# Attention stage: projecting the first value tile in slots 8, 9, 10, 10 and putting all four transposes of x ahead of the transposed maxima

## The diff under test

In the two steps that project values, the fourth quarter of the first tile moves from slot 11 to slot 10, so that slot 10 has two quarters. The transposes of x move from slots 8, 9, 11 and 13 to slots 8, 9, 10 and 11, and in the order of uses of the two banks the fourth one now comes ahead of "m" and not behind it. ScalarE and VectorE follow the same two tables for the copies of x; the bias addition to "v" stays at VectorE's k = 11 and its mask at ScalarE's k = 12.

```diff
@@ uses_of(g, last)
             if g == 1 and not last:
-                u += [f"x{tt}" for tt in range(TT - 1)]
+                u += [f"x{tt}" for tt in range(TT)]
             if g == NG - 1 and not last:
                 u += ["v0"]
             if not last or g < NG - 1:
                 u += ["m"]
-            if g == 1 and not last:
-                u += [f"x{TT - 1}"]
             if g == 0:
                 u += ["v3"]
@@
-        QUARTERS = {"q": (0, 1, 2, 3), "k": (4, 5, 6, 7), "v": (8, 9, 10, 11), "v'": (13, 14, 15, 15)}
-        X_TURNS = (8, 9, 11, 13)
+        QUARTERS = {"q": (0, 1, 2, 3), "k": (4, 5, 6, 7), "v": (8, 9, 10, 10), "v'": (13, 14, 15, 15)}
+        X_TURNS = (8, 9, 10, 11)
         MAX_TURN = 12
```

## The program it belongs to

```python
B, T, D, H = 16, 512, 512, 16                 # as used here, float32
xn = layer_norm(x)                            # per row of 512
q, k, v = xn @ q_w + q_b, xn @ k_w + k_b, xn @ v_w + v_b     # 16 heads of 32
att = softmax(einsum('bnhl,bmhl->bnmh', q, k) + (1 - mask) * -1e6, axis=m)
y = einsum('bnmh,bmhl->bnhl', att, v)
x = x + silu(layer_norm(y) * (1 + scale) + shift) @ out_w + out_b
...                                           # second block: linear attention, 8 heads
```

## Where the time went without the edit

| | |
|---|---|
| median of 3 runs | 2814.29 us (2809.64 to 2818.85) |
| profiled execution | 2816.7 us, span 2814.9 us |
| TensorE busy (PE) | 2676.0 us, 95% |
| VectorE busy (DVE) | 1823.3 us, 65% |
| ScalarE busy (ACT) | 1226.6 us, 44% |
| GpSimd busy (POOL) | 1343.4 us, 48% |
| from 200 to 1500 us (attention): PE, DVE, ACT, POOL busy | 1252.91, 833.72, 696.58, 796.81 us |
| from 1540 to 2800 us (projections): PE, DVE, ACT, POOL busy | 1209.73, 847.93, 432.36, 464.35 us |

### One profiled run, no edit

How to read it: one execution, slowest core, us unless ns; L and a number is a source line. 1 busy time by engine, 2 the same in 40 slices (tenths; PEclk the granted TensorE clock), 3 DMA queues, 4 the chain that set the end, 5 groups by cost and what they waited for, 6 DMA issues and landing times. The chain is left out here.

```text
span 2814.9 us, 43874 instructions
## 1 busy us (share of the span) xinstructions
PE 2676.0 (95%) x13890; PEld 1951.0 (69%) x13890; DVE 1823.3 (65%) x3276; ACT 1226.6 (44%) x2040; POOL 1343.4 (48%) x598
## 2 busy tenths in 40 slices
PE   6999999999999999999999689999999999999997
PEld 3566666656665666666664478888888888888886
DVE  4666666666666665666664666666777667766673
ACT  2455555555555555555555323333333333333332
POOL 0366656566656656665666234334333333333332
PEclk9999999999999999999998799999999999999999
DMA  7556656665666566656653411111111111111100
GB/s 182 124 96 96 101 78 97 99 100 78 97 100 99 79 96 98 95 81 94 95 80 58 147 35 50 49 49 49 49 45 49 45 40 42 41 49 44 39 30 31
DMA packets 114915, 211.44 MB, mean 75 GB/s; under 512 B 12408, under 2 KB 14508, under 8 KB 114876
## 3 DMA queue, kind: packets, MB, share of 16 engines
q1 hardware_dynamic: 78012, 143.81, 22.1%
q10 hardware_dynamic: 36864, 67.13, 17.9%
HBM read 74.87 MB, written 34.18 MB: 39 GB/s over the span
## 5 line engine op out<-in xcount | busy, mean ns | idle before, releaser
L879 DVE TENSOR_REDUCE negmax<-max_bank 128x1 f32<-128x512 f32 x1024 | 681.4, 687 | 311.3 <-PE max_bank L506 309.6
L745 ACT ACTIVATE probs<-exp_bank 128x512 f32<-128x512 f32 x1024 | 587.1, 596 | 530.6 <-PE exp_bank L521 494.5
L284 POOL TENSOR_TENSOR probs_sum<-probs_sum,probs 128x2048 f32<-128x2048 f32 x126 | 580.7, 4609 | 78.9 <-ACT probs L745 74.7
L284 POOL TENSOR_TENSOR probs_sum<-probs 128x2048 f32<-128x2048 f32 x63 | 287.7, 4567 | 571.3 <-ACT probs L745 571.3
L506 PE MATMUL max_bank<-k_stack,q_stack 98*128 98x512 f32 x1024 | 423.0, 417 | 22.7 <-DVE negmax L879 18.3
L521 PE MATMUL exp_bank<-q_stack,k_stack 100*128 100x512 f32 x1024 | 422.6, 424 | 22.4 <-ACT probs L745 21.7
L506 PEld LDWEIGHTS max_bank<-k_stack,q_stack 98*128 98x128 f32 x1024 | 193.7, 191 | 140.5 <-issue 58.8
L521 PEld LDWEIGHTS exp_bank<-q_stack,k_stack 100*128 100x128 f32 x1024 | 193.5, 190 | 128.1 <-ACT probs L745 72.8
L1500 POOL TENSOR_TENSOR sT_lo<-silu,sT_hi 128x512 fp32r<-128x512 f32 x128 | 172.9, 1371 | 176.4 <-DVE sT_hi L1615 176.4
L532 PE MATMUL y_bank<-probs,v_sb 128*32 128x512 f32 x2048 | 251.0, 608 | 0.0
L1281 PE MATMUL b_work<-ident,area 128*128 128x128 f32 x1536 | 192.9, 280 | 24.9 <-DMA b_sums<-sums_scratch 13.2
(11 more groups left out here) (203 smaller groups left out, 5294.8 us busy)
## 6 DMA issues: line engine op xcount, KB each, us to landing
q_stack<-q_stage ACTq DMA_DIRECT2D x128, 256.0 KB
k_stack<-k_stage ACTq DMA_DIRECT2D x128, 256.0 KB
x_sb<-in_x SPq DMA_DIRECT2D x16, 1024.0 KB, 5.7
q_stack<-q_stage SPq DMA_DIRECT2D x64, 256.0 KB
k_stack<-k_stage SPq DMA_DIRECT2D x64, 256.0 KB
yT_scratch<-y_stage SPq DMA_DIRECT2D x64, 256.0 KB
area<-yT_scratch SPq DMA_DIRECT2D x16, 1024.0 KB, 5.2
area<-in_x SPq DMA_DIRECT2D x64, 256.0 KB, 2.8
```

Source lines behind the costliest of these rows:

```text
L284: eng.tensor_tensor(probs_sum[:, :, :], so_far, probs[:, mt, :, :], ALU.add).then_inc(probs_added, 1)
L745: act.activation(probs[:, mt, j, :], exp_bank[k % 2][:, :], ACT.Exp).then_inc(exp_done, 1)
L879: dve.tensor_reduce(negmax[:, m:m + 1], max_bank[m % 2][:, :], AXX, ALU.max, negate=True).then_inc(max_done, 1)
```

## A guess before measuring

TensorE was taken to set the attention stage's pace (busy 1252.9 of 1300 us), so only waits ending on it count. Value steps -17 us and x steps +7 us gave -10 us, 2804 us, range 2795 to 2815 in 8 of 10 cases.

## On the chip

The edit hardly moved the run time (-0.24%).

The changed kernel takes 2808.14 us (median of 20 runs, 2805.06 to 2812.72) against 2815.13 us before (20 runs, 2809.46 to 2822.36): ratio 0.9976, 95% interval 0.9970 to 0.9983, about -7 us. The profiled execution took 2812.55 us with a span of 2810.7 us; it is one of the slowest of its 20.

What follows compares the result with a forecast made beforehand.

Steps and rivals of the forecast that it cites:

- The value steps: Steps g = 0 and g = 3: the second value tile's wait for its bank goes, 31 x 0.55 = -17 us.
- The rival: TensorE in g = 0 and g = 3 waits for ScalarE's value mask instead, regaining 0.25 us each: +7 us, 2821 us.
- The x steps: Steps g = 1: third transpose's new 0.9 us wait more than outweighs the fourth's removed wait, 15 x 0.45 = +7 us.
- The tail of the step behind the weighing: End of g = 1: only the fourth transpose and exp matmuls are left, an estimated 3.0 us.
- The likeliest class: Whole kernel: faster, chance 0.58, against 0.34 within 0.3% and 0.08 slower.

## Afterwards

### Why the prediction was right in its two terms and missed two others

The main cause of the -7 us is the wait that goes in the value steps, the 31 steps g = 0 and g = 3 that project two value tiles each. Before, the second tile's first matmul lost 0.5 us in each of them until VectorE had read the first tile's bank; with that tile finished ahead of the weighing of the values, these steps last 23.99 us in place of 24.49: -15.5 us. Three quarters of it are lost again in the 15 steps g = 1, in which the next row's x is transposed: they grew from 22.81 to 23.57 us (15 x 0.76 = +11.4 us). That makes -4.1 us. The other 3 us are explained by TensorE's granted clock, which in the kernel before falls now and then behind the steps g = 1: filling the waits there took -3.4 us (-0.8 to -5.9) off it. Sum: -15.5 + 11.4 - 3.4 = -7.5 us; measured -7.0 us, ratio 0.9976 (0.9970 to 0.9983). The first two terms are measured step by step; that the change saves the whole of the third is argued below and not shown by a run of its own.

**The value steps, forecast at 31 x 0.55 = -17 us because the wait for the first tile's bank goes: right.** The matmul behind the transposed maxima is followed by the second value tile after 0.31 us, where it took 0.80 us, and the steps are 0.50 us shorter. The rival, that ScalarE's value mask would take the place of the wait and leave only 0.25 us of gain in each, did not come about.

**The x steps, forecast at 15 x 0.45 = +7 us, because the third transpose has to wait 0.9 us for its bank, and part of that is won back by the fourth one's wait that goes: right in cause and nearly in size.** With only the transposes and their order of banks changed, the third transpose waited 0.77 us for the low part of the first tile, which VectorE computes from that bank; the step grew by 0.53 us (15 x 0.53 = +8 us), and the kernel took 2822.22 us, 7 us more than before. Computing that low part ahead of two maxima on VectorE, in the changed kernel, removed the wait and gave 2795.07 us, 13 us less than the changed kernel. So the wait is a matter of VectorE's order and not of ScalarE's load. The tail of the step behind the weighing, estimated at 3.0 us from a step without transposes, took 233.64 - 230.62 = 3.02 us.

**Missed: part of what the value steps gain is lost in the next step (15 x 0.23 = +3.4 us).** The forecast put the effect of the value part on the steps g = 1 at nothing. Yet with the value tile moved and nothing else, g = 1 grew from 22.81 to 23.04 us. In that step VectorE's first normalised tile of x does not end before GpSimd's long addition of probabilities does: in the rows read, the tile took 0.91 us before and 1.17 us after (0.90 to 0.97 and 1.14 to 1.19 us over the batch rows), each time ending 0.29 us behind the addition. The addition began 4.30 us into the step before (672.38 - 668.08) and 4.57 us after the change (214.98 - 210.41): TensorE came sooner, GpSimd did not in full. Cutting the addition to 16 of 512 columns in the changed kernel made the tile 0.54 us, shortened the step by 0.62 us and the kernel by 7 us. The Trainium skill, page "SBUF — State Buffer", section "SBUF: two separate sides", says that VectorE in a two-port mode and GpSimd take one pair of ports in turn, each for a whole instruction. By that rule, if the tile's instruction runs in such a mode, it should have its full time behind the addition; the trace agrees that it is held until the addition ends, but shows 0.29 us behind it, less than the 0.54 us of an undisturbed one (GpSimd's ends are rough in a profile). That the ports are the cause was not isolated here; that the addition is, was.

**Missed: the granted clock (about -3 us).** The forecast priced every matmul as before. Yet with the value tile moved and nothing else the granted clock fell from 1.0 to 0.5 (2.4 to 1.2 GHz) right behind the waits of 0.84 and 0.71 us at the end of g = 1 in 6 of 15 batch rows of one execution, and the kernel took 2811.5 us, 4 us less than before, where its step lengths promised 12.7 us. Six matmuls without use in these waits of each step g = 1 took it to 2799.85 us, and the same six in the kernel before gave -3.4 us (-0.8 to -5.9). In the changed kernel the fourth transpose no longer waits 0.84 us there, and its profile has no fall behind g = 1. That this saves the 3 us is a reading, since only one of its twenty executions was seen in a profile. For it speaks that the changed kernel took 8.3 us more than the filled kernel with the value tile moved, which has no falls in its profile, and the steps g = 1 and g = 2 account for 15 x (43.83 - 43.30) = 8.0 us of that. Against it stands that the kernel with only the transposes changed gained nothing that shows: +7 us, where its step lengths give +8 and the clock would take 3 off (its interval, +3.9 to +9.0, allows both). The clock also falls behind the attention, where the mean granted clock was 0.97 in both profiles. "TensorE: Matmul & The Clock Gate" of the Trainium skill, Part 1, says that the array runs at one of these two clocks depending on how busy it was, and that the moment differs from run to run. The traces agree: the granted clock averaged 1.00 and 0.57 over 4 us in two batch rows of one execution, behind the same instructions, and 0.976 to 0.981 over the eleven executions of that kernel.

**The sum, forecast at -10 us, 2804 us, range 2795 to 2815:** the time lies in the range, 4 us above the centre. The two missed terms, +3.4 and -3.4 us, nearly cancel, and that is luck: nothing in the forecast weighed them against each other. What is left of the difference is the sizes, -15.5 for -17 and +8 for +7. The likeliest class was given as more than 0.3% faster; the gain was 0.24%, short of it. An expected gain just over a bound deserved less than the 0.58 it had.

### What to carry to other kernels

When two stages share two banks in turn, a use should be finished ahead of a long piece of work that doesn't need its bank, so that the reader works under it; but look up where the reader has the reading in its own order, since moving the writer alone turns one wait into another (here computing the first tile's low part ahead of two maxima on VectorE as well was worth 13 us more). A wait on TensorE costs more than its length where the clock falls behind it, and two halves of a change measured apart then don't add up: read step lengths together with the granted clock before blaming either half.

### What the runs showed of the hardware that was not expected

- TensorE's granted clock fell to 0.5 behind the tail of a step in which it waited only 0.84 and 0.71 us, with transposes and matmuls between; matmuls of 512 columns then followed each other every 0.43 us and not every 0.23 us. It happened in 6 of 15 like places of one execution, and in 1 of 15 in the kernel before, which has the same two waits. With six matmuls put into the waits of each such step no fall was left in the profile.
- A VectorE tensor_scalar of 128x512 from and to SBUF, 0.54 us by itself, took 1.17 us beside a GpSimd addition of 128x2048 and ended 0.29 us behind it, in 14 of 15 batch rows, while VectorE's reductions from PSUM kept their 0.69 us beside the same addition.
